# Attention scores from two 12-bit parts in float32r on row tiles, in place of three bf16 parts

## The chip, the cores and the metric

The kernel runs on one core of a Trainium2 chip. The metric is device time in microseconds of one whole execution. It was 4349.06 us before the change (median of three runs, 4347.72 to 4353.2).

## What is computed

Thirty-two batches of 256 tokens with 128 features go through four layers. Each layer has a softmax attention with 16 heads of 8 dimensions (4 in layer 0) over the 256 tokens of its batch, and then a network of its own: in layer 0 a second attention across the heads of each token and eight experts weighted by a gate; in layer 1 a gated network with 384 hidden units and int8-like weights; in layer 2 eight routed experts, the best two of them weighted, and a shared one; in layer 3 one expert chosen for the whole batch. Layers 1 and 3 are causal, and layers 1 to 3 rotate queries and keys. The attention of layer 0, which the scores of this change belong to:

```python
q = (left @ Wq.T).reshape(N, S, H, Dh)
k = (left @ Wk.T).reshape(N, S, H, Dh)
v = (left @ Wv.T).reshape(N, S, H, Dh)
energy = jnp.einsum('nqhd,nkhd->nqkh', q, k)
att = jax.nn.softmax(energy / scale, axis=2)
out = jnp.einsum('nqkh,nkhd->nqhd', att, v)
```

## The kernel before

The layers run one after another, each over all 32 batches, and store their result in DRAM between. Within a layer each engine runs its own program. A step of it (`steps`, `in_order`) works on several batches at once: what stands in `ORDER`, `SCALAR_ORDER`, `VECTOR_ORDER` and `GPSIMD_ORDER` is the order of pieces of one step, written out by hand, for TensorE, ScalarE, VectorE and Pool. A piece of stage A, "high", "rest" or "middle" works two batches ahead, M and T one ahead, E, V and F on the current batch, O and Y on the one before. PSUM has a ring of three tiles of 1024 columns (two banks each), which the pieces A, O, M, E, F, T take in turn: TensorE waits until the tile's last reader (VectorE or ScalarE) is done, fills it, and signals.

Scores have to be exact to float32, so a query and a key are each split into three bf16 parts that add up to it. `high` (L755 and on, ScalarE) rounds to bf16, `remainder` (L923 on, VectorE, L933) subtracts, `middle` (ScalarE, L772) rounds the rest, `lowest` (Pool, L1263) subtracts again. SyncE then copies the parts by DMA (`stack`, L404 and L405) so that the nine products of parts, of 8 dimensions each, lie on the partitions of QS and KS: 72 rows in slots of a grid of 128. One head's scores are then one matmul, with up to 126 rows.

Two kinds of tile are made of them. M tiles (`stage_m`) have queries on partitions and keys along the row, and VectorE takes minus the maximum over the keys (`maxima`, L1010). T0 (`stage_t`) transposes these maxima, ScalarE rounds them to bf16 (L796), VectorE takes what is left (`max_low`, L1017), and two DMAs place both as rows 126 and 127 of QS, where KS holds ones. E tiles (`stage_e`) have keys on partitions and use all 128 rows, so that the maximum is already taken off; ScalarE takes the exponential (L778), and `values` multiplies with V on column tiles of 32 columns, four heads side by side. In causal layers an M or E tile also gets its mask, by bf16 matmuls of an identity with the mask. A step has 32 score matmuls for M and 32 for E: all with 256 moving columns in layers 0 and 2, in 16 tiles; half with 256 and half with 128 columns in layers 1 and 3, in 12 tiles. All matmuls are recorded at L475, transposes at L489, L531, L575 and L578. At the start Pool clears V, three KS and three QS (L1201 to L1210), and TensorE waits for all of it.

```python
"A0 O0 A1 O1 Y M0 E0 M1 E1 M2 E2 V0 V1 M3 E3 M4 E4 V2 V3 M5 E5 F0 V4 V5 F1 T0 A2",      # ORDER[1]
"A0 O0 F0 O1 A1 F1 F2 M0 F3 M1 F4 F5 M2 F6 F7 M3 E0 M4 E1 M5 E2 F8 V0 V1 M6 E3 E4 M7 E5 V2 V3 F9 T0 V4 V5 E6 "
"E7 Y V6 V7 A2",                                                                        # ORDER[2]
```

Of the kernel before, what the change touches and what calls it, by code (L numbers as in the profile page):

```python
# [28 lines left out]
F32 = mybir.dt.float32  # L29
BF16 = mybir.dt.bfloat16  # L30
I32 = mybir.dt.int32
U32 = mybir.dt.uint32
ALU = mybir.AluOpType
# [7 lines left out]
PARTS = 3  # L41
PIECES = 4
SLOTS = PARTS * PARTS
ROW_MAX = P - 2
KM, KE = ROW_MAX, P
# [12 lines left out]
def columns(fields):  # L58
# [50 lines left out]
]  # L109
VECTOR_ORDER = [  # L110
# [5 lines left out]
]  # L116
GPSIMD_ORDER = [
    "base rstd norm products0 x1 products1 inverse_rms lowest values",
    "base rstd norm lowest",
    "base rstd norm lowest",  # L120
    "base rstd norm lowest choose",
# [78 lines left out]
def build(nc, x_in_dram, weights_dram, ints_dram, const_dram, constb_dram, out_dram, layers=LAYERS):  # L200
    with ExitStack() as ctx:
# [33 lines left out]
        B.res = sb("res", [P, 2, S])  # L235
        B.parts = sb("parts", [P, 2, 2, PARTS, S], BF16)
        B.QS = [sb(f"QS{i}", [P, H, S], BF16) for i in range(STACKS)]
        B.KS = [sb(f"KS{i}", [P, H, S], BF16) for i in range(STACKS)]
# [3 lines left out]
        B.nmT = sb("nmT", [H, 2, 2, S], BF16)  # L242
# [5 lines left out]
        B.acc = sb("acc", [P, BLK, D])  # L248
# [6 lines left out]
        B.mix = sb("mix", [P, 2, S])  # L255
# [19 lines left out]
        B.sq, B.mixT, B.x1T, B.sq2 = B.sg[:, 0, 0:S], B.sg[:, 0, S:2 * S], B.sg[:, 1, 0:S], B.sg[:, 1, S:2 * S]  # L275
        B.x1b, B.x1, B.rT = B.rt[:, 0:2, :], B.rt[:, 2, :], B.sg[:, 0, 0:S]
# [16 lines left out]
        for l in range(layers):  # L293
# [16 lines left out]
            L.mid_ready = sem(q + "mid_ready")  # L310
# [11 lines left out]
            if l > 0:  # L322
                L.qk_ready, L.res_ready = sem(q + "qk_ready"), sem(q + "res_ready")
# [43 lines left out]
        vector_program(nc, block, B, layer_state, full, read, c, w_loaded, consts_loaded, constb, constb_ready)  # L367
# [4 lines left out]
def slot_rows(q_part, k_part):  # L372

    first = 32 * q_part + k_part
    return slice(first, first + 4 * HD, 4)


def sync_program(nc, block, B, layer_state, read, dram, const, w_sb, xres, consts_loaded, w_loaded):

    @block.sync  # L380
    def _(sp):
# [11 lines left out]
        for L in layer_state:  # L393
# [7 lines left out]
            def stack(p, t, part):  # L401

                for other in range(PARTS):
                    sp.dma_start(B.QS[t][slot_rows(part, other), :, :], B.parts[:, p, 0, part, :]).then_inc(L.stacked[p], DMA)  # L404
                    sp.dma_start(B.KS[t][slot_rows(other, part), :, :], B.parts[:, p, 1, part, :]).then_inc(L.stacked[p], DMA)  # L405

            def step(n, j):
                if works(n, 2):
# [6 lines left out]
                    sp.wait_ge(L.mid_ready, ready_count)  # L415
                    stack(p, t, 1)
                    sp.wait_ge(L.parts_ready, ready_count)
                    stack(p, t, 2)
                if works(n, 1):
                    read(sp, L, n + 1, "T", 0)  # L420
                    for part in range(2):
                        sp.dma_start(B.QS[(j + 1) % STACKS][ROW_MAX + part:ROW_MAX + part + 1, :, :],
                                     B.nmT[:, (j + 1) % 2, part, :]).then_inc(L.max_placed, DMA)
# [17 lines left out]
def m_tiles(causal):  # L441

    if causal:
        return [(0, 8 * t, 8, P) for t in range(2)] + [(1, 4 * t, 4, S) for t in range(4)]
    return [(b, 4 * t, 4, S) for b in range(BLK) for t in range(4)]


def e_tiles(causal):

    group = lambda j: [4 * i + j for i in range(4)]
    if causal:
        return [(0, group(j), 0, S) for j in range(4)] + [(1, group(j) + group(j + 1), P, P) for j in (0, 2)]
    return [(b, group(j), 0, S) for b in range(BLK) for j in range(4)]


def tensor_program(nc, block, B, layer_state, ring, pOZ, pY, c, ident, identb, cb, consts_loaded, cleared, constb_ready, w_loaded, read):
    @block.tensor
    def _(pe):  # L460
        pe.wait_ge(consts_loaded, 2 * DMA)
        pe.wait_ge(cleared, 2 * STACKS + 3)
        pe.wait_ge(constb_ready, 1)
        for L in layer_state:
# [41 lines left out]
            def stage_m(m, q, s, k):  # L506
                if k == 0:
                    pe.wait_ge(L.stacked[q], SLOTS * DMA * (m + 2 - q))
                b, h0, heads, keys = m_tiles(L.causal)[k]
                tile, filled = take(m, "M", k)  # L510
                per_bank = BANK // keys
                for i in range(heads):
                    at = i * keys
                    if L.causal and i % per_bank == 0:

                        diag = tile[:, at:at + BANK].rearrange("p (h k) -> p h k", k=keys)[:, :, keys - P:keys]
                        for j in range(0, per_bank, 2):
                            mm(diag[:, j:j + 2, :], identb, cb("maskM").rearrange("p (h k) -> p h k", k=P),
                               start=j == 0, stop=False, loose=True)
                    t = mm(tile[:, at:at + keys], B.QS[s][0:KM, h0 + i, b * P:(b + 1) * P],  # L520
                           B.KS[s][0:KM, h0 + i, 0:keys], start=not L.causal, stop=True, loose=L.causal)
# [12 lines left out]
            def stage_e(n, p, s, k):  # L534
# [5 lines left out]
                for i, h in enumerate(heads):  # L540
# [941 lines left out]
```

## Time and profile before

| | before |
|---|---|
| median of three runs | 4349.06 us |
| the profiled execution, its own time | 4354.39 us |
| its span | 4352.6 us |
| granted TensorE clock, mean | 0.944 |
| TensorE busy | 3551.8 us (82%) |
| VectorE busy | 2868.3 us (66%) |
| ScalarE busy | 1898.1 us (44%) |
| Pool busy | 1369.8 us (31%) |
| layer 0, from the busy table by stretches | about 0 to 1395 us |
| layer 1 | about 1395 to 2205 us |
| layer 2 | about 2205 to 3605 us |
| layer 3 | about 3605 to 4353 us |

The span runs from the first to the last instruction of the execution that the profiler took. PE is TensorE's matmuls, PEld its weight loads, which lie beside them, DVE is VectorE, ACT ScalarE. A matmul's record is longer than the time it adds to a stream, since the next one starts before it ends; so the price of one in a stream is read from start to start. A matmul in plain f32 has two records, one in bf16 has one.

### The profile page before, as it was taken

The numbers are of one execution on the slowest core, as the hardware profiler recorded it, in microseconds if no ns is written. First come the engines' busy times: TensorE is split into PE (matmuls) and PEld (weight loads), VectorE is DVE, ScalarE is ACT, GpSimd is POOL, SyncE is SP. The second block draws the span as 40 slices with busy tenths as digits, with TensorE's granted clock in tenths as the row PEclk, the third lists the DMA queues.
The fourth block names the chain that finished last, engine by engine and source line by source line (L and its number), as shares of the span: only waits on it lengthen the run. The fifth ranks groups of instructions, "written<-read, shape, count | busy, mean of one in ns | idle before, by whom it ended". The sixth has DMA issues, their size and how long they took to land. (4 is left out here: it accounts for less than half of the span.)

```text
span 4352.6 us, 83671 instructions
## 1 busy us (share of the span) xinstructions
PE 3551.8 (82%) x29188; PEld 2607.9 (60%) x29188; DVE 2868.3 (66%) x5577; ACT 1898.1 (44%) x2979; POOL 1369.8 (31%) x1549
## 2 busy tenths in 40 slices
PE   3777777676776898898969998988888997999998
PEld 1444444444443676676747776777777775776766
DVE  5887787887873555565546666666656664766765
ACT  1434334433343355555524444443444443655655
POOL 8676676676762211111111010101010101222221
PEclk7899898998998899999979999999999998999999
DMA  2111111111111222222121111111111101222221
GB/s 73 35 35 38 35 38 38 31 41 34 35 36 51 66 66 61 62 65 60 51 72 36 32 39 31 38 32 37 33 33 37 32 23 45 69 70 69 72 68 50
DMA packets 368004, 203.51 MB, mean 47 GB/s; under 512 B 26736, under 2 KB 366832, under 8 KB 367216
## 3 DMA queue, kind: packets, MB, share of 16 engines
q1 hardware_dynamic: 345072, 181.29, 15.0%
q10 hardware_dynamic: 22528, 16.79, 1.3%
q8 instruction: 260, 4.26, 0.4%
q14 instruction: 144, 1.18, 0.1%
HBM read 28.10 MB, written 16.78 MB: 10 GB/s over the span
## 5 line engine op out<-in xcount | busy, mean ns | idle before, releaser
L1010 DVE TENSOR_REDUCE nm<-ring 128x4 f32<-128x1024 f32 (+1 forms) x896 | 1088.7, 1220 | 424.5 <-PE ring L475 412.0
L778 ACT ACTIVATE prob<-ring 128x1024 f32<-128x1024 f32 x896 | 910.8, 1024 | 628.7 <-PE ring L475 620.6
L475 PE MATMUL ring<-KS,QS 126*128 126x256 bf16 x4096 | 620.2, 268 | 228.1 <-DVE nm L1010 176.4
L475 PE MATMUL ring<-QS,KS 128*128 128x256 bf16 (+1 forms) x4096 | 595.9, 262 | 122.6 <-DVE nm L1010 80.0
L475 PEld LDWEIGHTS ring<-KS,QS 126*128 126x128 bf16 x4096 | 370.5, 101 | 415.5 <-DVE nm L1010 230.3
L475 PE MATMUL ring<-xnT,w_even 128*128 128x256 f32 x2304 | 546.8, 388 | 22.9 <-DVE nm L1010 16.6
L475 PE MATMUL ring<-constb_sb 128*128 128x256 bf16 x2048 | 480.9, 276 | 59.4 <-ACT prob L778 36.5
L475 PEld LDWEIGHTS ring<-QS,KS 128*128 128x128 bf16 x4096 | 363.2, 99 | 236.1 <-DVE nm L1010 101.1
L475 PE MATMUL pOZ<-prob,V 128*32 128x256 f32 (+1 forms) x8192 | 497.7, 367 | 3.6 <-ACT prob L778 3.5
L475 PEld LDWEIGHTS ring<-xnT,w_even 128*128 128x128 f32 x2304 | 431.9, 194 | 87.6 <-DVE nm L1010 25.3
L1263 POOL TENSOR_TENSOR parts<-res,parts 128x512 bf16<-128x512 f32 x128 | 148.5, 1160 | 739.1 <-ACT parts L772 739.1
L1222 POOL TENSOR_SCALAR ve<-mv 128x2 f32<-128x2 f32 x128 | 29.4, 230 | 1102.6 <-issue 684.1
L1114 DVE TENSOR_TENSOR g<-ring,sg 128x512 f32<-128x512 f32 (+1 forms) x256 | 168.2, 657 | 257.4 <-ACT sg L811 257.1
L811 ACT ACTIVATE sg<-ring 128x512 f32<-128x512 f32 x320 | 177.5, 555 | 357.5 <-PE ring L475 357.2
L475 PEld LDWEIGHTS pOZ<-prob,V 128*32 128x32 f32 x8192 | 216.5, 112 | 175.9 <-issue 93.5
L1252 POOL TENSOR_TENSOR xb<-x,w_even 128x256 f32<-128x256 f32 x64 | 46.9, 732 | 831.7 <-DVE xo L1152 831.7
L475 PE MATMUL ring<-w_even,sg 128*128 128x512 f32 (+2 forms) x512 | 221.4, 559 | 96.3 <-ACT g L822 96.0
L475 PEld LDWEIGHTS ring<-constb_sb 128*128 128x128 bf16 x2048 | 179.4, 97 | 172.8 <-issue 53.9
L475 PE MATMUL ring<-xnT,w_odd 128*128 128x256 f32 (+1 forms) x960 | 253.3, 402 | 16.1 <-ACT xnT L754 16.0
L475 PE MATMUL ring<-w_even,g 128*128 128x128 f32 x2048 | 247.9, 280 | 1.1 <-ACT prob L778 1.1
L475 PEld LDWEIGHTS ring<-w_even,g 128*128 128x128 f32 x2048 | 236.3, 194 | 19.7 <-issue 13.2
L475 PEld LDWEIGHTS ring<-xnT,w_odd 128*128 128x128 f32 x960 | 181.0, 202 | 53.5 <-ACT xnT L754 17.7
(170 smaller groups left out, 5352.1 us busy)
## 6 DMA issues: line engine op xcount, KB each, us to landing
QS<-parts SPq DMA_DIRECT2D x1152, 64.0 KB
KS<-parts SPq DMA_DIRECT2D x1152, 64.0 KB
xres<-xo SPq DMA_DIRECT2D x96, 128.0 KB, 1.7
x<-xres ACTq DMA_DIRECT2D x96, 128.0 KB, 2.1
x<-x_dram ACTq DMA_DIRECT2D x32, 128.0 KB, 2.1
QS<-nmT SPq DMA_DIRECT2D x256, 8.0 KB, 1.8
out_dram<-xo SPq DMA_DIRECT2D x32, 128.0 KB, 1.8
w_even<-w_dram SPq DMA_DIRECT2D x1, 4038.0 KB, 12.5
```

The costliest lines, as they stand in the source:

```text
L475: return pe.matmul(out, lhsT, rhs, start=start, stop=stop, skip_group_check=loose)
L778: act.activation(B.prob[:, k % PROBS, :], tile[:, :], ACT.Exp, scale=SCALE).then_inc(done, 1)
L811: act.activation(B.sg[:, k % 2, 0:width], tile[:, 0:width], ACT.Silu).then_inc(L.gated, 1)
L1010: dve.tensor_reduce(B.nm[:, b, h0:h0 + heads], tile[:, :].rearrange("p (h k) -> p h k", k=keys), AX.X, ALU.max, negate=True).then_inc(done, 1)
L1114: dve.tensor_tensor(g, tile[:, BANK:BANK + width], B.sg[:, k % 2, 0:width], ALU.mult).then_inc(done, 1)
L1222: pool.tensor_scalar(B.ve[:, :], B.mv[:, :, 1], 1e-5, None, ALU.add).then_inc(L.ln_var, 1)
L1252: t = pool.tensor_tensor(B.xb[:, s, :], B.x[:, s, :], w("bo"), ALU.add)
L1263: pool.tensor_tensor(B.parts[:, q, :, 2, :], B.res[:, :, :], B.parts[:, q, :, 1, :], ALU.subtract)\
```

## The change

Queries and keys are split into two parts of 12 bits each. VectorE clears the low 12 bits with a bitwise AND against a constant -4096 held in SBUF (`high_half`), and the exact rest is the second part: subtracted on Pool in layers 1 to 3 (`low_half`), on VectorE in layer 0. ScalarE's `high`, `middle` and its copy in T0 are gone; VectorE does that AND too. Four products of parts of 8 dimensions make 32 rows. Even heads lie on partitions 0 and on, odd heads on partitions 64 and on, so QS and KS are 8 heads wide in float32, as many bytes as before. Each DMA of `stack` takes every second partition of a part (64 rows of 1024 bytes); there are 16 a batch in place of 18, with 64 KB each as before. The score matmuls read the parts as float32r, with 32 rows (34 in E tiles, with the two rows of the maximum), and alternate between the two halves of the partitions; the even heads write to the first bank of a tile, the odd ones to the second. In causal layers both masks of a tile come first. The heads are dealt out to the tiles anew, and `values` keeps going round its four column tiles. The VectorE piece "split" stands in the place of "rest" in layer 0, ahead of M0 in layer 1, ahead of F1 in layer 2, and ahead of `finish` in layer 3. QS is no longer cleared. `acc` and `mix` share memory with other buffers.

```diff
-PARTS = 3
+PARTS = 2
+GROUPS = 2
+HALF = P // GROUPS
+KEEP = -4096
-SLOTS = PARTS * PARTS
-ROW_MAX = P - 2
+SLOTS = PARTS * PARTS * GROUPS
+ROW_MAX = PARTS * PARTS * HD
...
 VECTOR_ORDER = [
-    "stats O0 A1 M0 rest finish M1 M2 M3 M4 M5 F0 F1 T0 A2",
+    "stats O0 A1 split M0 finish M1 M2 M3 M4 M5 F0 F1 T0 A2",
...
+def slot_rows(group, q_part, k_part):
+
+    first = HALF * group + PARTS * q_part + k_part
+    return slice(first, first + 4 * HD, 4)
+
+def head_rows(h, rows):
+
+    first = HALF * (h % GROUPS)
+    return slice(first, first + rows), h // GROUPS
...
                 for other in range(PARTS):
-                    sp.dma_start(B.QS[t][slot_rows(part, other), :, :], B.parts[:, p, 0, part, :]).then_inc(L.stacked[p], DMA)
-                    sp.dma_start(B.KS[t][slot_rows(other, part), :, :], B.parts[:, p, 1, part, :]).then_inc(L.stacked[p], DMA)
+                    for g in range(GROUPS):
+                        q, k = B.parts[g:P:GROUPS, p, 0, part, :], B.parts[g:P:GROUPS, p, 1, part, :]
+                        sp.dma_start(B.QS[t][slot_rows(g, part, other), :, :], q).then_inc(L.stacked[p], DMA)
+                        sp.dma_start(B.KS[t][slot_rows(g, other, part), :, :], k).then_inc(L.stacked[p], DMA)
...
+def in_turn(heads):
+
+    half = len(heads) // 2
+    return [i for pair in zip(range(half), range(half, len(heads))) for i in pair]
...
-                    t = mm(tile[:, at:at + keys], B.QS[s][0:KM, h0 + i, b * P:(b + 1) * P],
-                           B.KS[s][0:KM, h0 + i, 0:keys], start=not L.causal, stop=True, loose=L.causal)
+                for at in range(0, TILE if L.causal else 0, BANK):
+
+                    diag = tile[:, at:at + BANK].rearrange("p (h k) -> p h k", k=keys)[:, :, keys - P:keys]
+                    for j in range(0, per_bank, 2):
+                        mm(diag[:, j:j + 2, :], identb, cb("maskM").rearrange("p (h k) -> p h k", k=P),
+                           start=j == 0, stop=False, loose=True)
+                for i in in_turn(heads):
+                    rows, j = head_rows(heads[i], ROW_MAX)
+                    t = mm(tile[:, i * keys:(i + 1) * keys], B.QS[s][rows, j, b * P:(b + 1) * P].bitcast(F32R),
+                           B.KS[s][rows, j, 0:keys].bitcast(F32R), start=not L.causal, stop=True, loose=L.causal)
...
+                for i in in_turn(heads):
+                    rows, j = head_rows(heads[i], ROW_MAX + 2)
+                    t = mm(tile[:, i * queries:(i + 1) * queries], B.KS[s][rows, j, b * P:(b + 1) * P].bitcast(F32R),
+                           B.QS[s][rows, j, q0:q0 + queries].bitcast(F32R), start=not L.causal, stop=True, loose=L.causal)
...
-            def remainder(m, q, s):
-
+            def high_half(out, src):
+
+                return dve.tensor_scalar(out.bitcast(I32), src.bitcast(I32), B.keep[0:src.shape[0], 0:1], None, ALU.bitwise_and)
+
+            def split(m, q, s):
+
+                need(dve, L.stacked[q], SLOTS * DMA * (m - q))
                 if L.rope:
-                    src, ready = B.qk[:, :, :], L.res_ready
+                    dve.wait_ge(L.qk_ready, m + 1)
+                    high_half(B.parts[:, q, :, 0, :], B.qk[:, :, :]).then_inc(L.hi_ready, 1)
                 else:
-                    tile, ready = full(dve, L, m, "A", 1)
+                    tile, done = full(dve, L, m, "A", 1)
                     src = tile[:, 0:2 * S].rearrange("p (a t) -> p a t", a=2)
-                dve.wait_ge(L.hi_ready, m + 1)
-                need(dve, L.parts_ready, m)
-                dve.tensor_tensor(B.res[:, :, :], src, B.parts[:, q, :, 0, :], ALU.subtract).then_inc(ready, 1)
+                    high_half(B.parts[:, q, :, 0, :], src).then_inc(L.hi_ready, 1)
+                    dve.wait_ge(L.hi_ready, m + 1)
+                    dve.tensor_tensor(B.parts[:, q, :, 1, :], src, B.parts[:, q, :, 0, :], ALU.subtract).then_inc(done, 1)
...
                 tile, done = full(dve, L, m, "T", 0)
+                need(dve, L.max_placed, 2 * DMA * (m - 1))
+                high_half(B.nmT[:, q, 0, :], tile[0:H, 0:S]).then_inc(L.max_high, 1)
                 dve.wait_ge(L.max_high, m + 1)
...
         for i in range(STACKS):
-            pool.wait_ge(cleared, 2 * i + 1)
+            pool.wait_ge(cleared, i + 1)
             pool.memset(B.KS[i][:, :, :], 1.0).then_inc(cleared, 1)
-            pool.wait_ge(cleared, 2 * i + 2)
-            pool.memset(B.QS[i][:, :, :], 0.0).then_inc(cleared, 1)
-        pool.wait_ge(cleared, 2 * STACKS + 1)
+        pool.wait_ge(cleared, STACKS + 1)
+        pool.memset(B.keep[:, :], KEEP).then_inc(cleared, 1)
+        pool.wait_ge(cleared, STACKS + 2)
...
-            def lowest(m, q, s):
-                pool.wait_ge(L.mid_ready, m + 1)
-                pool.tensor_tensor(B.parts[:, q, :, 2, :], B.res[:, :, :], B.parts[:, q, :, 1, :], ALU.subtract)\
+            def low_half(m, q, s):
+                pool.wait_ge(L.hi_ready, m + 1)
+                pool.tensor_tensor(B.parts[:, q, :, 1, :], B.qk[:, :, :], B.parts[:, q, :, 0, :], ALU.subtract)\
                     .then_inc(L.parts_ready, 1)
```

## Rows read from the trace of the kernel before

**Rows 1.** Busy by stretches: stretch, PE, PEld, DVE, ACT, POOL, clock, DMA, GB/s.

```profile
500.00:600.00 100.00, 76.04 (x535) 47.78 (x533) 81.56 (x114) 39.89 (x78) 68.59 (x71) 0.88 0.14 38
1700.00:1800.00 100.00, 91.45 (x902) 70.44 (x900) 58.80 (x108) 52.68 (x71) 19.20 (x27) 1.00 0.23 63
2400.00:2500.00 100.00, 90.44 (x721) 71.36 (x720) 63.88 (x175) 39.87 (x55) 8.84 (x12) 1.00 0.11 30
3900.00:4000.00 100.00, 94.40 (x979) 72.62 (x978) 70.75 (x162) 58.26 (x86) 27.59 (x40) 1.00 0.26 71
```

**Rows 2.** List of waits, 100 to 1300 us: total us, times, longest.

```profile
PE ring L475 <- DVE nm L1010: 209.8, 142, 3.2
...
DVE nm L1010 <- PE ring L475: 107.8, 87, 2.3
```

**Rows 3.** Timeline of TensorE, layer 1: start, length, engine, line, out<-in.

```profile
1802.61 0.39 PE L475 MATMUL ring<-KS,QS 126*128 126x128 bf16 x4
1802.84 0.38 PE L475 MATMUL ring<-constb_sb 128*128 128x256 bf16 x2
...
1807.69 0.38 PE L475 MATMUL ring<-QS,KS 128*128 128x256 bf16 x2
1808.00 1.07 PE L475 MATMUL pOZ<-prob,V 128*32 128x256 f32 x16
1809.00 0.28 PE L475 MATMUL ring<-constb_sb 128*128 128x256 bf16 x1
```

**Rows 4.** Timeline of TensorE, layer 2.

```profile
2561.28 3.72 PE L475 MATMUL ring<-xnT,w_even 128*128 128x256 f32 x16 [0.54 <-DVE nm L1010]
2564.83 0.60 PE L475 MATMUL ring<-KS,QS 126*128 126x256 bf16 x4
2565.27 2.76 PE L475 MATMUL ring<-xnT,w_even 128*128 128x256 f32 x12
...
2571.74 0.61 PE L475 MATMUL ring<-KS,QS 126*128 126x256 bf16 x4 [1.03 <-ACT prob L778]
```

**Rows 5.** Timeline of TensorE, layer 0: the gate, then an E tile.

```profile
931.33 0.61 PE L475 MATMUL ring<-w_even,sg 128*128 128x8 f32 x4
931.80 0.60 PE L475 MATMUL ring<-QS,KS 128*128 128x256 bf16 x4
```

**Rows 6.** Groups by line and form, weight loads: busy us, mean ns.

```profile
L475 PEld LDWEIGHTS ring<-xnT,w_even 128*128 128x128 f32 x2304 | 431.9, 194 | 87.6 <-DVE nm L1010 25.3 <-ACT xnT L754 7.4 <-DVE gl L945 0.6
...
L475 PEld LDWEIGHTS ring<-QS,KS 128*128 128x128 bf16 x4096 | 363.2, 99 | 236.1 <-DVE nm L1010 101.1 <-DVE acc L1061 49.7 <-issue 40.8
...
L575 PEld LDWEIGHTS ring<-const_sb,oz 128*128 128x128 f32 x512 | 57.4, 146 | 63.3 <-issue 28.3 <-DVE nmT L1017 22.0 <-ACT oz L785 8.8
```

**Rows 7.** Groups by line and form, VectorE.

```profile
L933 DVE TENSOR_TENSOR res<-qk,parts 128x512 f32<-128x512 f32 x96 | 65.8, 685 | 2.8 <-ACT parts L765 2.8
...
L1017 DVE TENSOR_TENSOR nmT<-ring,nmT 16x256 bf16<-16x256 f32 x128 | 52.5, 410 | 60.1 <-ACT nmT L796 60.1
...
L885 DVE TENSOR_SCALAR w_odd<-w_odd 128x1152 f32<-128x1152 int32 x1 | 0.8, 751 | 0.0
```

**Rows 8.** A wait of 1500 to 2100 us, then a record of layer 1.

```profile
PEld ring L489 <- DVE nmT L1017: 16.5, 21, 1.1
...
1819.54 0.41 DVE L1017 TENSOR_TENSOR nmT<-ring,nmT 16x256 bf16<-16x256 f32 x1
```

**Rows 9.** List of waits, 3700 to 4300 us.

```profile
DVE nmT L1017 <- ACT nmT L796: 44.1, 28, 1.6
...
PE ring L575 <- DVE nmT L1017: 10.3, 25, 0.5
```

**Rows 10.** Timeline of the start.

```profile
21.18 3.51 POOL L1206 MEMSET QS<- 128x4096 bf16 x1
...
25.07 2.04 PE L475 MATMUL ring<-w_even 128*128 128x256 f32 x4 [25.07 <-POOL V L1210]
```

More of the change, by code:

```diff
@@ L29 @@
 F32 = mybir.dt.float32
+F32R = mybir.dt.float32r
 BF16 = mybir.dt.bfloat16
@@ L104 @@
 SCALAR_ORDER = [
[4 rows of a table removed]
[4 rows of a table added]
 ]
 VECTOR_ORDER = [
[1 row of a table removed]
[1 row of a table added]
     "mix0 M7 A2 T0",
[3 rows of a table removed]
[3 rows of a table added]
 ]
 GPSIMD_ORDER = [
[L118 to L121, printed above, removed]
+    "base rstd norm products0 x1 products1 inverse_rms values",
+    "base rstd norm low",
+    "base rstd norm low",
+    "base rstd norm low choose",
 ]
@@ L234, in build @@
         B.qk = sb("qk", [P, 2, S])
[L235 to L238, printed above, removed]
+        B.parts = sb("parts", [P, 2, 2, PARTS, S])
+        B.keep = sb("keep", [P, 1], I32)
+        B.QS = [sb(f"QS{i}", [P, H // GROUPS, S]) for i in range(STACKS)]
+        B.KS = [sb(f"KS{i}", [P, H // GROUPS, S]) for i in range(STACKS)]
         B.V = sb("V", [P, 2, BLK, H * 32])
@@ L508, in stage_m @@
                     pe.wait_ge(L.stacked[q], SLOTS * DMA * (m + 2 - q))
-                b, h0, heads, keys = m_tiles(L.causal)[k]
+                b, heads, keys = m_tiles(L.causal)[k]
                 tile, filled = take(m, "M", k)
                 per_bank = BANK // keys
[L512 to L519, printed above, removed]
-                    t = mm(tile[:, at:at + keys], B.QS[s][0:KM, h0 + i, b * P:(b + 1) * P],
-                           B.KS[s][0:KM, h0 + i, 0:keys], start=not L.causal, stop=True, loose=L.causal)
+                for at in range(0, TILE if L.causal else 0, BANK):
[7 more added lines that the diff above has]
+                           B.KS[s][rows, j, 0:keys].bitcast(F32R), start=not L.causal, stop=True, loose=L.causal)
                 t.then_inc(filled, 1)
@@ L557, in values @@
                 prob = B.prob[:, k % PROBS, :]
-                for i, h in enumerate(heads):
+                for i in value_turn(heads):
+                    h = heads[i]
                     g, r = h // 4, h % 4 // 2
@@ L791, in normalised @@
                 act.activation(B.on[:, :], tile[:, 0:S], ACT.Copy).then_inc(done, 1)
-            def maximum_transposed(m, q, s):
-                tile, _ = full(act, L, m, "T", 0)
-                need(act, L.max_placed, 2 * DMA * (m - 1))
-                act.activation(B.nmT[:, q, 0, :], tile[0:H, 0:S], ACT.Copy).then_inc(L.max_high, 1)
             def copy_tile(n, k, dst):
@@ L861, in _, with vector_program @@
             steps(act, in_order(SCALAR_ORDER[l], actions))
-def vector_program(nc, block, B, layer_state, full, read, c, w_loaded, consts_loaded, constb, constb_ready):
+def vector_program(nc, block, B, layer_state, full, read, c, w_loaded, consts_loaded, cleared, constb, constb_ready):
     @block.vector
@@ L1007, in maxima @@
                 for k in ks:
-                    b, h0, heads, keys = m_tiles(L.causal)[k]
+                    b, heads, keys = m_tiles(L.causal)[k]
                     tile, done = full(dve, L, m, "M", k)
-                    dve.tensor_reduce(B.nm[:, b, h0:h0 + heads], tile[:, :].rearrange("p (h k) -> p h k", k=keys),
+                    n = len(heads) // GROUPS
+                    out = B.nm[:, b, :].rearrange("p (g j) -> p g j", g=GROUPS)[:, :, heads[0] // GROUPS:heads[0] // GROUPS + n]
+                    dve.tensor_reduce(out, tile[:, :].rearrange("p (g j k) -> p g j k", g=GROUPS, k=keys),
                                       AX.X, ALU.max, negate=True).then_inc(done, 1)
```

84 lines of the change are left out of this document (35 added, 49 removed), and 14 rows, old and new, of tables (SCALAR_ORDER, VECTOR_ORDER).

## The prediction, made before the changed kernel ran

> **What bounds the kernel now.** I read the busy table by stretches first, to find the four layers and what each waits for. In [rows 1] the four lines stand for layers 0 to 3, which take some 1390, 810, 1400 and 750 us (the table of the section on the profile). Layer 0 has VectorE at 82% and TensorE at 76% with a granted clock of 0.88; the other three have TensorE at 90 to 94% with the clock at 0.98 to 1.00 and VectorE far lower. Then the list of waits: over 1200 us of layer 0 TensorE stands 209.8 us for the maxima of L1010, and VectorE 107.8 us for TensorE [rows 2]. So layer 0 is paced by VectorE's list of work, which is handed back and forth through the ring; layers 1 to 3 are paced by TensorE, with short waits on the ring in the score stretches.
>
> **Price of a score matmul now.** In layer 1 four score matmuls of 128 columns go from 1802.61 to 1802.84, 0.056 us each [rows 3]. In layer 2 four of 256 columns go from 2564.83 to 2565.27, 0.110 us each [rows 4]. A step of layers 0 and 2 has 64 of 256 columns: 7.0 us. A step of layers 1 and 3 has 32 of 256 and 32 of 128: 5.3 us. Layer 1's step is about 24.5 us, layer 3's 22, layer 2's 43, layer 0's 41.
>
> **float32r on row tiles.** No row shows float32r or row tiles, so it is bounded. Below: a two-byte price per pass, with two heads at once on the two halves of the array: 0.055 us for 256 columns, 0.028 for 128. Above: plain f32, whose 256-column matmul is two records of 0.222 us (16 records from 2561.28 to 2564.83 for eight calls [rows 4]), halved by pairing: 0.222 us. A floor of its own is the weight load. The gate's records with 8 columns need 0.117 us each (four from 931.33 to 931.80), where a stream of 8 columns costs nearly nothing: that is a four-byte load of 128 columns, in series [rows 5]. The load records say 99 ns for bf16, 194 for f32 and 146 for the f32 transposes [rows 6]; the transposes are the only four-byte matmuls with one record per call, as I take float32r to be, so I put its load between, nearer 0.06 than 0.117. I take the pair at 0.112 us for either width: 0.056 us a matmul. That is 0.053 saved on each of 256 columns, and nothing on 128. So -3.4 us a step in layers 0 and 2, -1.7 in layers 1 and 3.
>
> The Trainium skill (TensorE: Matmul & The Clock Gate, Weight-path perf modes) says that the fast weight load is on only for types other than FP32; the 0.117 us of [rows 5] against the 0.056 us of a whole bf16 matmul agrees. By that rule alone, with loads one after another, a score matmul would cost about 107 ns at either width (an estimate from that page's columns by 1.2 GHz), and the pairing would save nothing; rival 3 is that case, worked out from rows. The skill's TensorEngine Tiling (Key Properties) says that different tiles load and multiply in parallel, which would give the pair price; no row here shows it for loads on row tiles.
>
> **Changes of tiling.** The values stage is the one that already cuts the array (128 by 32). Around it the trace shows what a change costs: the matmuls at 1807.69 are x2 and last 0.38 us, yet the next record starts at 1808.00. An undisturbed successor starts 0.16 us before the end (2564.83 + 0.60 against 2565.27 [rows 4]), so at 1807.91. And the values end at 1809.07 with the next at 1809.00 [rows 3]. Each way costs 0.09 us. Masks stay bf16 on the whole array. In the causal layers 1 and 3 each of 12 tiles goes mask, scores, mask: 24 changes a step, of which 2 or 3 stand there today ahead of values: 21 new, +1.9 us. In layer 2 the score tiles stand in runs between f32 work. If the 32 rows of a maximum tile are one kind of tiling and the 34 rows of an E tile another, M next to E changes too; counted through the order of layer 2 that is 17 new ones, +1.5 us, and 22 in layer 0. A run also ends on a pair whose second half runs alone, 0.03 to 0.05 us; I take +0.4 us a step for it in layers 1 and 3.
>
> **The vector, scalar and Pool work.** Layers 1 to 3: the subtraction of 685 ns goes to Pool, in the place of one of the same length there; in its place on VectorE comes a bitwise AND of 128x512. Its nearest row is L885, 751 ns for 1152 words from SBUF, which gives 0.34 us; at the price of L933 it is 0.685 [rows 7]. I take 0.4. VectorE has room in these layers. Layer 0: L933 stays and the AND of PSUM is added; between 0.34 and 0.685, and nearer the second, since it reads PSUM, as L1017 does, which takes 410 ns for 256 words, I take 0.65 us. In all layers T0 gains a second VectorE operation of about 0.4 us (L1017 is 410) and loses ScalarE's copy ahead of it. ScalarE loses three copies a step; I cost that at nothing, since its exponentials wait for TensorE, and where TensorE waits for them (1.03 us in [rows 4]) a table load stands ahead of the first one. The wait of the AND on the stacking DMAs of two batches earlier is covered: they are a whole step old by then, and SP issues 16 of 64 KB in place of 18.
>
> **The sum.**
> - Layer 0: VectorE +0.65 and +0.4, less 0.2 of waits for ScalarE: +0.85 us a step, all on the path, x32 = +27. TensorE's 3.4 less 2.0 does not show, because it waits there for VectorE.
> - Layer 1: -1.7 +1.9 +0.4 = +0.6. T0: TensorE's next transposes wait for L1017 21 times in 600 us, 0.8 us each, and VectorE comes to it at 1819.54 [rows 8]. There the AND adds its whole 0.4. Sum +1.0; 0.2 of it falls where TensorE waits anyway. +0.8 x32 = +26.
> - Layer 2: -3.4 +1.5 = -1.9 on TensorE. Nine of the 16 tiles stand in the stretches with ring waits ([rows 4], the third line), which VectorE and ScalarE set. I count under half: -0.7 x32 = -22.
> - Layer 3: +0.6; T0 gains here, since VectorE stands 44.1 us over 28 steps for ScalarE's copy, and of it 0.25 us a step reaches TensorE through L575 [rows 9]: +0.35 x32 = +11.
> - Head: TensorE's first matmul, at 25.07, is released by Pool's last clear [rows 10]. Three of the six big clears go, at 3.51 us each, 10.5. -10.
> Sum +32 us on the 4354.4 us of the profiled execution (span 4352.6). The median of the runs is 4349.1, 5 lower, so 4381: 0.7% slower.
>
> **Rivals.**
> 1. Faster: the change of tiling is hidden for row tiles by other heads' work, or at half of 0.09, and layer 2 is as TensorE-bound as its 90% says. Then layers 1 and 3 stand at -0.6 and -0.9 us a step, layer 2 at -2.5 x0.7 = -1.8, layer 0 at +0.6: -19 -29 -57 +19 -10 = -96, near 4255 to 4290. It decides once a change costs under about 0.06 us. For it: the busy shares of [rows 1]. Against: both sides of every values group in [rows 3] show 0.09. A quarter.
> 2. float32r streams at half the rate of bf16, as each f32 record does (0.222 against 0.110, [rows 4]): the pair saves nothing at 256, and the changes stay. Layers 1 and 3: +2.1 and +1.6 a step, layer 2 +1.0, layer 0 +0.85: +67 +51 +32 +27 -10 = +167, 4516. It does not do what it says then. 0.17.
> 3. Loads in series at 0.117 [rows 5]: nothing at 256, +0.06 x32 = +1.9 us a step at 128 in the causal layers: a further 110 us on rival 2, about 4620. Against: the 146 ns of [rows 6]. 0.13. With full f32 price (0.222) it would be some 5 us more a step everywhere; 0.03.
> A slip of the clock belongs to the slower side: layer 0 has 0.88 at 76% busy, the others about 1.0 [rows 1].
>
> **How the numbers follow.** Forecast 0.42, by itself 4340 to 4430 with the ends of the AND, of the changes (0.06 to 0.12) and of layer 2's share (0 to -1.9). Rival 1 0.25, rival 2 0.17, rival 3 and its worse form 0.16. The range reaches from rival 1 to past rival 2: 4270 to 4560. A measurement of this kernel tells about 0.2% from no change. Faster by more: rival 1 and a little of the forecast, 0.29. Within: 0.08. Slower: 0.63.
>
> **What would show it.** Score records with start to start near 0.056 us in pairs (rivals 2 and 3: 0.107 or more); 0.09 us between the last mask and the first score record; VectorE in layer 0 busier by 1 us a step and that layer longer by 25 us; L489 waiting longer in layer 1 and L575 shorter in layer 3; first matmul near 15 us in place of 25. Layer 2 shorter while 1 and 3 are longer is the pattern of the forecast; all three shorter is rival 1. It would be wrong if float32r has a price per width that no row hints at.

## The result, and the profile after

| | before | after |
|---|---|---|
| median of four runs each | 4349.12 us | 4877.81 us |
| all runs | 4347.7 to 4353.2 | 4858.0 to 4888.4 |
| ratio of the two | | 1.1209 (1.1171 to 1.1246) |
| the profiled execution, its span | 4352.6 us | 4886.6 us |
| granted TensorE clock, mean | 0.944 | 0.808 |

The change makes the kernel 12.1% slower. The forecast was 4381 us with a range of 4270 to 4560: the direction was right, the size missed by 497 us.

The page of the changed kernel, the busy times and the row of the granted clock in 40 slices:

```profile
PE 4186.9 (86%) x29188; PEld 2809.0 (57%) x29188; DVE 2853.9 (58%) x5737; ACT 1720.1 (35%) x2595; POOL 1328.2 (27%) x1515
...
PEclk7777777777777887978979999999998987777777
```

The same clock row of the kernel before:

```profile
PEclk7899898998998899999979999999999998999999
```

VectorE and ScalarE are busy for less time than before. TensorE has as many instructions as before (29188) and is busy 635 us longer. The clock row hints why: 7 where layer 0 stood mostly at 8 and 9, and 7 in the whole of layer 3, where it stood at 9.

The steps make this exact. A step is read from the stores of a layer's result (the record xo<-pY, one a batch): from the third to the 27th of a layer, divided by 24. Those four stretches, one a layer, as the busy table by stretches gives them for TensorE, first before, then after (stretch, length, busy time, clock, DMA, GB/s):

```profile
224.15:1217.51 993.36, 705.33 (x4947) 0.90 0.13 36
1522.17:2092.69 570.52, 514.36 (x5042) 0.99 0.23 63
2417.15:3467.96 1050.81, 941.26 (x7060) 0.99 0.13 35
3744.83:4256.35 511.52, 471.23 (x4851) 0.99 0.26 70
```

```profile
223.86:1308.93 1085.07, 847.72 (x4946) 0.74 0.11 31
1634.09:2336.05 701.96, 643.53 (x5042) 0.83 0.16 47
2687.98:3796.85 1108.87, 1007.32 (x7060) 0.91 0.10 30
4093.28:4762.61 669.33, 641.16 (x4850) 0.74 0.17 50
```

| us a step | layer 0 | layer 1 | layer 2 | layer 3 |
|---|---|---|---|---|
| before | 41.39 | 23.77 | 43.78 | 21.31 |
| after | 45.21 | 29.25 | 46.20 | 27.89 |
| forecast of the difference | +0.85 | +0.8 | -0.7 | +0.35 |
| measured difference | +3.82 | +5.48 | +2.42 | +6.58 |

Times 32 the differences make 586 us, more than the 529 of the medians: the first matmul starts 13 us earlier, and the starts and ends of the layers, which lie outside these stretches, lost less. All four layers are longer, so the pattern of the forecast (layer 2 shorter) does not show in the changed kernel itself.

Layer 3 loses most, with TensorE busy for 96% of the stretch (641.16 of 669.33 us): it hardly waits, it runs slower. The timeline of TensorE in a step of layer 3 after shows the moment:

```profile
4341.18 0.61 PE L501 MATMUL ring<-constb_sb 128*128 128x256 bf16 x4 [0.59 <-DVE nm L1024]
4341.72 0.66 PE L501 MATMUL ring<-KS,QS 32*128 32x128 f32 x8
4342.31 0.39 PE L501 MATMUL ring<-constb_sb 128*128 128x256 bf16 x2
4342.64 0.57 PE L501 MATMUL ring<-QS,KS 34*128 34x256 f32 x4
4343.14 0.60 PE L501 MATMUL ring<-constb_sb 128*128 128x256 bf16 x2
4343.68 0.79 PE L501 MATMUL ring<-KS,QS 32*128 32x256 f32 x4
```

And the table by stretches of 2 us around it, TensorE alone:

```profile
4340.00:4342.00 2.00, 1.41 (x15) 1.00 0.17 46
4342.00:4344.00 2.00, 2.00 (x18) 0.73 0.31 86
4344.00:4346.00 2.00, 2.00 (x14) 0.50 0.25 73
...
4362.00:4364.00 2.00, 2.00 (x18) 0.65 0.10 20
4364.00:4366.00 2.00, 2.00 (x12) 1.00 0.21 65
```

In the midst of a run of score tiles, with no wait but the 0.59 us at its start (e10 below has that too, at full clock), the clock goes from 1.00 to 0.50 of its full speed (2.4 to 1.2 GHz). The same two masks then last 0.60 us where they lasted 0.39. Some 20 us later, after the values and the projections, it is back. The mean of 0.74 over 24 steps says that it is so in most of them. The Trainium skill (TensorE: Matmul & The Clock Gate, Why this matters for your kernels) advises to keep idle gaps between matmul bursts short so as not to lose the clock. The only gap in these rows is the 0.59 us, e10 has it too and keeps the clock, and here the clock falls all the same. One thing that changed is what the score matmuls feed, 32 and 34 rows in place of 126 and 128; the experiments test it against the type and the tiling.

### The profile page after: what moved, and what is told of

Read it like the earlier page. It is cut to its first block and busy times, and to the rows that moved or that the text cites. A ratio compares the mean times of both kernels' runs of the same rounds, so it can differ in the third digit from the quotient of the medians.

```text
span 4886.6 us, 82958 instructions
## 1 busy us (share of the span) xinstructions
PE 4186.9 (86%) x29188; PEld 2809.0 (57%) x29188; DVE 2853.9 (58%) x5737; ACT 1720.1 (35%) x2595; POOL 1328.2 (27%) x1515
## 5 line engine op out<-in xcount | busy, mean ns | idle before, releaser
L501 PE MATMUL ring<-KS,QS 32*128 32x256 f32 x4096 | 561.8, 368 | 141.0 <-DVE nm L1024 80.4
L501 PE MATMUL ring<-QS,KS 34*128 34x256 f32 (+1 forms) x4096 | 566.2, 373 | 118.7 <-DVE nm L1024 74.0
L501 PE MATMUL pOZ<-prob,V 128*32 128x256 f32 (+1 forms) x8192 | 658.0, 458 | 3.1 <-ACT prob L787 3.1
L501 PEld LDWEIGHTS ring<-KS,QS 32*128 32x128 f32 x4096 | 357.7, 221 | 440.5 <-issue 219.0
L501 PEld LDWEIGHTS ring<-QS,KS 34*128 34x128 f32 x4096 | 368.4, 229 | 346.0 <-issue 178.4
L501 PE MATMUL ring<-constb_sb 128*128 128x256 bf16 x2048 | 438.1, 325 | 43.1 <-DVE nm L1024 17.3
L501 PE MATMUL ring<-w_even,sg 128*128 128x512 f32 (+2 forms) x512 | 268.0, 661 | 100.2 <-ACT g L826 100.2
L501 PEld LDWEIGHTS ring<-w_even,g 128*128 128x128 f32 x2048 | 318.5, 249 | 23.7 <-issue 20.1
L501 PE MATMUL ring<-w_even,g 128*128 128x128 f32 x2048 | 330.7, 337 | 1.3 <-ACT prob L787 1.3
L501 PEld LDWEIGHTS ring<-w_even,sg 128*128 128x128 f32 x512 | 124.2, 301 | 218.8 <-issue 107.2
```

The source lines that it names most:

```text
L501: return pe.matmul(out, lhsT, rhs, start=start, stop=stop, skip_group_check=loose)
```

## The experiments

Each has the program of one of the two kernels but for the edit that is shown or told. "Step" and "clock" are read as above, for layers 0 to 3. A time without a ratio is that of one run.

| | us | clock | step | clock by layer |
|---|---|---|---|---|
| before | 4349.1 | 0.944 | 41.39, 23.77, 43.78, 21.31 | 0.90, 0.99, 0.99, 0.99 |
| after | 4877.8 | 0.808 | 45.21, 29.25, 46.20, 27.89 | 0.74, 0.83, 0.91, 0.74 |
| e1_rows62 | 4512.4 | 0.902 | 44.06, 25.15, 44.80, 21.90 | 0.81, 0.99, 0.95, 0.99 |
| e2_full_f32r | 4480.0 | 0.935 | 43.09, 25.46, 43.65, 22.37 | 0.86, 0.99, 1.00, 0.99 |
| e3_bf16_tiles | 4532.5 | 0.850 | 44.81, 24.30, 44.83, 23.09 | 0.73, 0.96, 0.92, 0.87 |
| e4_bf16_66rows | 4461.5 | 0.903 | 43.38, 23.75, 45.36, 21.30 | 0.81, 0.99, 0.95, 0.99 |
| e5_rows40 | 4610.0 | 0.863 | 44.80, 25.75, 44.80, 23.85 | 0.74, 0.96, 0.94, 0.89 |
| e6_no_turns | 4502.9 | 0.906 | 44.22, 25.07, 44.46, 22.15 | 0.80, 0.99, 0.96, 0.99 |
| e7_scalar_round | 4455.1 | 0.908 | 42.95, 24.74, 44.63, 21.97 | 0.82, 0.99, 0.95, 0.99 |
| e8_vector_only | 4423.0 | 0.936 | 43.23, 24.10, 43.59, 21.49 | 0.87, 0.99, 1.00, 1.00 |
| e9_one_half | 5203.8 | 0.816 | 47.51, 31.19, 47.40, 31.20 | 0.72, 0.88, 0.93, 0.77 |
| e10_rows34 | 4684.7 | 0.848 | 44.80, 26.82, 44.82, 24.81 | 0.75, 0.92, 0.94, 0.86 |
| e11_98rows | 4378.9 | 0.931 | 41.53, 23.66, 44.77, 21.28 | 0.88, 0.99, 0.96, 0.99 |
| e12_head | 4338.2 | 0.945 | 41.39, 23.64, 43.67, 21.33 | 0.90, 0.99, 0.99, 0.99 |

### More rows: e1_rows62

The changed kernel, whose score matmuls take nearly the whole half of the array; the added rows of QS hold zeros, so the result is the same. Pool clears QS again at the start for it. M and E tiles, 32 and 34 rows before, are now both of the 64-row kind of tiling, so the changes between them are gone too.

```diff
-ROW_MAX = PARTS * PARTS * HD
+ROW_MAX = HALF - 2
...
             pool.memset(B.KS[i][:, :, :], 1.0).then_inc(cleared, 1)
+            pool.memset(B.QS[i][:, :, :], 0.0)
```

> The changed kernel with 62 rows (64 in E tiles) per head in place of 32 (34): the added rows hold zeros in QS, the two rows of the maximum move to 62 and 63 of each half, and M and E tiles use the same tiling. The granted clock fell from 0.944 to 0.808 with the change, and these theories say why. Rows: matmuls that feed few of the 128 rows count as little work, and the clock falls; then it returns to 0.92 or more here and the time to 4350 to 4450 us. Changes of tiling: the array stands empty at each of them; here only those between M and E go, so the clock stays under 0.85 and the time at 4800 to 4880. Type: float32r itself; clock 0.81, 4870.

4512.4 us, ratio to before 1.037 (1.0353 to 1.0387): 365 of the 529 us are gone, with the same number of TensorE instructions and of columns. Layer 3's clock is back at 0.99 and its step at 21.90; there a mask always stands between M and E, so no change of tiling went. The time lies above the range expected of the rows (4350 to 4450) and far below that of the other two theories: rows of zeros, with the changes between M and E in layers 0 and 2, are worth 7.5% of the changed kernel's time.

### The type on the whole array: e2_full_f32r

The changed kernel with every score matmul on all 128 rows. By that it sums two heads and leaves out the maximum, and the exponential's scale is cut by 64 to hold its values in bounds; KS and QS are cleared to zero.

```diff
-    first = HALF * (h % GROUPS)
-    return slice(first, first + rows), h // GROUPS
+    return slice(0, P), h // GROUPS
```

> The changed kernel with every score matmul over all 128 partitions, so that no score matmul changes the tiling (two heads are summed, the maxima are multiplied by zero and the exponential is scaled down by 64: scores are not those of the reference). Rows and changes of tiling: clock back at 0.92 or more. Type: clock near 0.81. It also prices float32r on the whole array: 0.11 us for 256 columns if it streams as bf16, 0.21 if at half the rate; time 4350 to 4450 in the first case.

4480.0 us, 30 above the range expected, with the clock at 0.935, near the 0.944 of before: float32r on all rows hardly costs clock. Layer by layer (0.86, 0.99, 1.00, 0.99) the clock is that of e8 (0.87, 0.99, 1.00, 1.00), which has VectorE's added work on the bf16 kernel. It costs time where nothing is paired. Timeline of TensorE in layer 2, then in layer 3:

```profile
3016.60 0.74 PE L500 MATMUL ring<-KS,QS 128*128 128x256 f32 x4
3017.18 0.64 PE L500 MATMUL ring<-QS,KS 128*128 128x256 f32 x4
...
4199.40 1.09 PE L500 MATMUL ring<-KS,QS 128*128 128x128 f32 x8
4200.33 0.39 PE L500 MATMUL ring<-constb_sb 128*128 128x256 bf16 x2
```

Four of 256 columns take 0.58 us, 0.145 each, against 0.110 in bf16 [rows 4] and 0.222 for a record of plain f32. Eight of 128 columns, as many columns in all, take 0.93, 0.116 each, against 0.056 in bf16 [rows 3]. So the price goes by the matmul and little by its columns: the four-byte load sets it.

### The tiles in bf16: e3_bf16_tiles

The changed kernel, whose score matmuls read the upper two bytes of the same words on the same 32 and 34 rows, so that the scores are only near the right ones.

```diff
-                    t = mm(tile[:, i * keys:(i + 1) * keys], B.QS[s][rows, j, b * P:(b + 1) * P].bitcast(F32R),
...
+                    t = mm(tile[:, i * keys:(i + 1) * keys], B.QS[s][rows, j, b * P:(b + 1) * P].bitcast(BF16)[:, 1::2],
...
```

(and so for the other three operands)

> The changed kernel with the same rows read as bf16 (the upper halves of the words, so products of rounded parts), on the same row tiles. Rows and changes of tiling: clock 0.79 to 0.83, 4800 to 4900 us. Type: clock back at 0.92 or more, 4350 to 4450.

4532.5 us, clock 0.850, between what the two theories expected. On few rows the type does matter, 345 us of it. A part of that is there at the high clock as well. Timeline of TensorE in layer 1:

```profile
1801.61 0.40 PE L501 MATMUL ring<-KS,QS 32*128 32x128 bf16 x8
1801.94 0.39 PE L501 MATMUL ring<-constb_sb 128*128 128x256 bf16 x2
```

A tile of eight takes 0.33 us where float32r takes 0.59 (below). But bf16 loses the clock too: layer 0 stands at 0.73, as low as with float32r.

### Fewer rows in the kernel before: e4_bf16_66rows and e11_98rows

The cleanest test of the rows: the kernel before in bf16, whole array, no row tiles, no work for VectorE, and one constant changed (98 in place of 66 for e11). It leaves out the products in the other rows and the maximum, and the exponential's scale is cut by 64 in both.

```diff
-KM, KE = ROW_MAX, P
+KM, KE = 66, 66
```

> The kernel before with its bf16 score matmuls over 66 rows in place of 126 and 128, still on the whole array (products and the maximum are left out, the exponential is scaled down by 64). Rows: the clock falls under 0.944, to 0.82 to 0.92, and the time rises to 4400 to 4700. Changes of tiling and type: nothing moves, 0.94 and 4340 to 4360.

> As e4_bf16_66rows (the kernel before on the whole array, clock 0.903, 4462 us), with 98 rows. If rows count in steps of 32 or smoothly, the clock lies between 0.903 and 0.944 and the time between 4349 and 4462 us, near 4400. If only crossing half the array counts, 0.944 and 4350.

4461.5 us with 66 rows, clock 0.903; 4378.9 with 98 rows, clock 0.931; 4349.1 with 126 and 128, clock 0.944. Both lie in the ranges expected of the rows. The 83 us between e4 and e11 are the rows' alone; those between e11 and the kernel before hold the cut scale too. The four stretches of e4:

```profile
230.16:1271.17 1041.01, 799.89 (x4947) 0.81 0.13 35
1583.06:2153.14 570.08, 514.24 (x5043) 0.99 0.23 63
2483.70:3572.41 1088.71, 985.62 (x7060) 0.95 0.12 34
3852.31:4363.41 511.10, 472.26 (x4851) 0.99 0.26 70
```

At the high clock nothing has changed: layers 1 and 3 have the step of before to 0.02 us, and four matmuls of 256 columns take 0.45 us as in [rows 4]. Timeline of TensorE, layer 2 of e4:

```profile
2603.93 0.61 PE L475 MATMUL ring<-KS,QS 66*128 66x256 bf16 x4
2604.38 0.60 PE L475 MATMUL ring<-QS,KS 66*128 66x256 bf16 x4
```

The Trainium skill (TensorE: Matmul & The Clock Gate, Why this matters for your kernels) says that a matmul over 32 rows takes the time of one over 128. These records, of 66 rows, agree as far as they go: 0.45 us for four, as with 126 and 128. Yet the kernel is 112 us longer, since in layers 0 and 2 the whole stream of TensorE's work loses clock (0.90 to 0.81, 0.99 to 0.95).

### How few rows: e5_rows40 and e10_rows34

As e1, with 40 and 42 rows, and with 34 and 36, in M and E tiles.

```diff
-ROW_MAX = PARTS * PARTS * HD
+ROW_MAX = PARTS * PARTS * HD + 8
```

> As e1_rows62, with 40 rows in M tiles and 42 in E tiles in place of 62 and 64: both are one tiling as there, so no change between M and E, but nearly as few rows as the changed kernel. Rows: the clock stays low, 0.80 to 0.84, time 4750 to 4880 us. Changes of tiling between M and E: like e1_rows62, 0.90 and 4510 us.

> As e5_rows40 with 34 rows in M tiles and 36 in E tiles: two rows more than the changed kernel, but M tiles are of the 64-row kind like E tiles. If the number of rows fed sets the clock, it stands at 0.81 to 0.84 and the time at 4750 to 4880 us, near the changed kernel. If M's kind of tiling (32 rows) and the changes between M and E make the step from e5_rows40 (0.863, 4610 us) to the changed kernel (0.808, 4878 us), it stands at 0.85 to 0.865 and 4600 to 4670.

4610.0 and 4684.7 us. Neither lies in a range that was expected: with 40 rows the loss is larger than the changes between M and E alone would leave and smaller than the rows were thought to make it, and with 34 rows it lies between the two. With e1 and the changed kernel this makes a row of 62, 40, 34 and 32 rows in M tiles: 4512, 4610, 4685, 4878 us, clock 0.902, 0.863, 0.848, 0.808. From 34 to 32 is 193 us, far more than two rows' share. With 32 rows the M tiles are of the 32-row kind. That kind costs changes of tiling beside E tiles in layers 0 and 2 (below), but in layers 1 and 3 masks always stand between; there too the step falls from 29.25 to 26.82 and from 27.89 to 24.81, and there the difference is the clock (0.83 to 0.92, 0.74 to 0.86). e10 passes the place of layer 3 shown above at high clock:

```profile
4101.19 0.61 PE L501 MATMUL ring<-constb_sb 128*128 128x256 bf16 x4 [0.59 <-DVE nm L1024]
4101.73 0.66 PE L501 MATMUL ring<-KS,QS 34*128 34x128 f32 x8
...
4103.41 0.50 PE L501 MATMUL ring<-KS,QS 34*128 34x256 f32 x4
4103.84 0.39 PE L501 MATMUL ring<-constb_sb 128*128 128x256 bf16 x2
```

Why the 32-row kind takes so much more clock than two rows would is not settled: no run changed the kind and kept the rows.

### Does the pairing work: e6_no_turns and e9_one_half

Both start from e1. In e6 the heads of a tile come in order, all of one half and then all of the other. In e9 all heads are read from the first half, so nothing can run side by side; odd heads compute with the rows of even ones.

```diff
-    return [i for pair in zip(range(half), range(half, len(heads))) for i in pair]
+    return [*range(len(heads))]
```

```diff
-    first = HALF * (h % GROUPS)
-    return slice(first, first + rows), h // GROUPS
+    return slice(0, rows), h // GROUPS
```

> e1_rows62 with the heads of a tile taken in plain order, all of one half of the partitions and then all of the other, so that neighbours can't run beside each other. If the two halves do run side by side in e1_rows62, a tile of four score matmuls of 256 columns, 0.43 us there at the high clock, takes 0.5 us or more, and layer 3's step goes from 21.9 to 23 us or more. If they don't, nothing changes: 4500 to 4520 us.

> e1_rows62 with every head read from partitions 0 to 63 (odd heads compute with the even heads' rows, so their scores are those of a neighbour): no two score matmuls can lie on different halves. e6_no_turns left a tile at 0.43 us, so the order of the heads does not matter; this tells whether the halves do. If side by side work on two halves is what makes 0.43, a tile of four takes 0.55 us or more and layer 3's step passes 23 us. If it stays at 0.43 us and 4500 us, the halves do nothing.

e6 takes 4502.9 us, no slower than e1: the order within a tile does not matter. e9 takes 5203.8 us, 691 more than e1, though its mean clock is down only to 0.816. Timeline of TensorE in layer 3 of e9:

```profile
4806.16 1.10 PE L500 MATMUL ring<-KS,QS 62*128 62x128 f32 x8
4807.20 0.20 PE L500 MATMUL ring<-w_odd,sel_g 128*1 128x8 f32 x2
```

Eight of 128 columns on one half take 1.04 us, on two halves 0.59 (below), each with the change back. So the halves do load and multiply at the same time, and rivals 2 and 3 fall. The Trainium skill (TensorEngine Tiling, Key Properties) says of tiles that they load and multiply in parallel; these records agree. What the halves do not seem to do is add up for the clock: e7 (below), without VectorE's ANDs like the kernel before, feeds 62 rows in each of two halves and has 0.82, 0.99, 0.95, 0.99; e4 feeds 66 rows once and has 0.81, 0.99, 0.95, 0.99. The two differ in type and order too, so this is a reading of two runs and not a test.

### VectorE's share: e7_scalar_round and e8_vector_only

e7 starts from e1: ScalarE rounds to float32r, at the places where it rounded to bf16 before, and both ANDs leave VectorE.

```diff
+                act.activation(B.parts[:, q, :, 0, :].bitcast(F32R), src, ACT.Copy).then_inc(L.hi_ready, 1)
...
-                    high_half(B.parts[:, q, :, 0, :], src).then_inc(L.hi_ready, 1)
...
-                high_half(B.nmT[:, q, 0, :], tile[0:H, 0:S]).then_inc(L.max_high, 1)
```

e8 is the kernel before with the ANDs added on VectorE, into a buffer that nobody reads, and its `acc` and `mix` in shared memory as in the change.

```diff
+                if not L.rope:
+                    dve.tensor_scalar(B.junk[:, :, :].bitcast(I32), src.bitcast(I32), B.keep[:, 0:1], None, ALU.bitwise_and)
...
+                dve.tensor_scalar(B.junk[0:H, 0, :].bitcast(I32), tile[0:H, 0:S].bitcast(I32), B.keep[0:H, 0:1], None, ALU.bitwise_and)
```

> e1_rows62 with the upper halves made by ScalarE again, by a copy that rounds to float32r, at the places that the kernel before has for its copies; the two ANDs of VectorE go. VectorE's part of the loss: layer 0's step falls from 44.1 us by 0.6 to 1.2, in all 20 to 50 us, to 4460 to 4495. If layer 0 is slower through the clock alone, it stays at 4500 to 4515.

> The kernel before with VectorE's added work alone: an AND of 128x512 in layer 0 and one of 16x256 at each T0, both into a buffer that nobody reads (and acc and mix in shared memory, as in the change). If VectorE paces layer 0: its step goes from 41.4 to 42.3 or more, the clock stays near 0.94, 4375 to 4400 us. If it has room there: 4345 to 4360.

e7: 4455.1 us, ratio to before 1.0246 (1.0224 to 1.0268), 57 less than e1; layer 0's step is 1.11 shorter, layer 1's 0.41. e8: 4423.0 us, ratio 1.0169 (1.0155 to 1.0183), above the 4375 to 4400 expected: the ANDs, with the shared memory, add 74 us to the kernel before, 1.84 us a step in layer 0. Of that some is clock again (0.90 to 0.87); that TensorE loses it by waiting more for VectorE there is likely and was not tested. VectorE's new instructions, groups of the changed kernel:

```profile
L932 DVE TENSOR_SCALAR nmT<-ring,keep 16x256 int32<-16x256 int32 x128 | 59.7, 466 | 44.8 <-PE ring L557 44.6
...
L932 DVE TENSOR_SCALAR parts<-qk,keep 128x512 int32<-128x512 int32 x96 | 46.7, 487 | 9.7
...
L932 DVE TENSOR_SCALAR parts<-ring,keep 128x512 int32<-128x512 int32 x32 | 23.8, 742 | 2.9 <-PE ring L501 2.9
```

### The head alone: e12_head

The kernel before, its six big clears written as four-byte words (0x3F803F80 is two ones in bf16).

```diff
-            pool.memset(B.KS[i][:, :, :], 1.0).then_inc(cleared, 1)
+            pool.memset(B.KS[i][:, :, :].bitcast(I32), 0x3F803F80).then_inc(cleared, 1)
...
-            pool.memset(B.QS[i][:, :, :], 0.0).then_inc(cleared, 1)
+            pool.memset(B.QS[i][:, :, :].bitcast(F32), 0.0).then_inc(cleared, 1)
```

> The kernel before with its six big clears written as 2048 words of four bytes in place of 4096 of two. In the changed kernel three clears of 2048 words took 1.9 us each where one of 4096 takes 3.5, and the first matmul came at 12.0 in place of 25.1 us. Six short clears end near 14 us: first matmul at 14 to 15, the whole 10 us shorter, 4336 to 4342 us. If the start is bound by the loads, under 5 us. This is the one part of the change's gain that can be had alone.

4338.2 us (11 runs), ratio 0.9978 (0.9969 to 0.9987): 10.4 us less than before, and faster than both kernels. A clear of as many bytes lasts 1.80 us in place of 3.51 [rows 10], and the first matmul starts at 14.82. The first of Pool's clears in e12:

```profile
2.60 1.80 POOL L1204 MEMSET KS<- 128x2048 int32 x1
```

## Why the prediction was wrong

**The failed step** is the one that took every duration at the clock of before. A change of it was named in one sentence ("A slip of the clock belongs to the slower side"), with no term in the sum and no price among the rivals. A chain of kernels puts a number on it. Its first line is the rows (and the cut scale of the exponential), its third VectorE's work; the other two hold more than one difference:

| from | to | difference | us |
|---|---|---|---|
| before | e4 | 66 rows, still bf16 on the whole array | +112 |
| e4 | e7 | float32r, two halves, masks first, Pool's part, clears, the exponential's full scale | -6 |
| e7 | e1 | the ANDs on VectorE in place of ScalarE's roundings | +57 |
| e1 | after | 32 and 34 rows in place of 62 and 64, two kinds of tiling in place of one | +365 |

477 of the 529 us come with fewer rows, and the clock falls with them; 193 of the 477 come in the step from 34 rows to 32, where the kind of tiling of the M tiles changes as well and the two were not told apart. (The last line holds the changes between M and E tiles too, which e1 has not; the rows of layer 2 show some four a step that no wait covers, 0.4 us a step. Layers 1 and 3, where no M stands next to an E, have 4.10 and 5.99 us a step of that line, layers 0 and 2 1.15 and 1.40.) The other two lines are what my sum was about: +51, where the sum said +32. That nearness is in part luck. e1, whose rows are near those of e4 and whose clock is the same in every layer, tests the sum at a nearly equal clock. Its steps less those of e4 are +0.68, +1.40, -0.56 and +0.60 us, against the forecast +0.85, +0.8, -0.7 and +0.35: the forecast pattern, with layer 1 short by 0.6. But the forecast of layer 2 held 17 new changes of tiling, eight of them between M and E, which e1 does not have: without these it would have been a larger gain than -0.7, so layer 2 was forecast too well.

**Price of a pair: right in its bounds, short by one load a tile.** Timeline of TensorE, layer 1 after, at high clock:

```profile
2028.59 0.39 PE L501 MATMUL ring<-constb_sb 128*128 128x256 bf16 x2
2028.91 0.50 PE L501 MATMUL ring<-KS,QS 32*128 32x256 f32 x4
2029.34 0.61 PE L501 MATMUL ring<-constb_sb 128*128 128x256 bf16 x4
2029.88 0.66 PE L501 MATMUL ring<-QS,KS 34*128 34x128 f32 x8
2030.47 0.70 PE L501 MATMUL ring<-xnT,w_odd 128*128 128x256 f32 x2
```

Two masks take 0.32 us, 0.22 of columns and 0.10 of a change. The tile of four then takes 0.43: two pairs at 0.11 are 0.22, the change back 0.10, and 0.11 is left. The tile of eight takes 0.59: four pairs 0.44 and the change leave 0.05. The starts of the single records in the trace bear both out: from the first pair to the second it is 0.22 us at 256 columns and 0.16 at 128, and from there on 0.11 from pair to pair at 128, as forecast. What is left is thus the wait of each run's second pair, which I read as a four-byte load that nothing hides. In bf16 on the same tiles (e3) the second pair comes after 0.125 and 0.068 us, so it does belong to the type. e1's 0.31 below, where nothing changes, has 0.09 of it as well. Eight tiles of four and four of eight a step make 1.1 us in layers 1 and 3, for which I had 0.4.

**Change of tiling: right.** 0.10 us against the forecast 0.09. That M next to E is a change too, because 32 and 34 rows are two kinds, is borne out too. Timeline of TensorE in layer 2 after, then of e1, where both are of one kind:

```profile
3019.98 0.50 PE L501 MATMUL ring<-KS,QS 32*128 32x256 f32 x4
3020.41 1.99 PE L501 MATMUL ring<-xnT,w_even 128*128 128x256 f32 x8
...
3030.34 0.50 PE L501 MATMUL ring<-QS,KS 34*128 34x256 f32 x4 [0.21 <-DVE shared L1130]
3030.78 0.50 PE L501 MATMUL ring<-KS,QS 32*128 32x256 f32 x4
```

```profile
2731.96 0.50 PE L501 MATMUL ring<-QS,KS 64*128 64x256 f32 x4 [0.21 <-DVE shared L1130]
2732.27 0.49 PE L501 MATMUL ring<-KS,QS 62*128 62x256 f32 x4
```

0.44 us from tile to tile with a change of kind, 0.31 without. The first pair of rows says more: a tile between f32 work takes 0.43 us, where four bf16 matmuls took 0.44 [rows 4]. So a lone tile gains next to nothing even at high clock, where the prices of the prediction (two pairs and two changes, 0.40) had it gain 0.04.

**VectorE.** The AND from PSUM takes 742 ns (0.65 forecast), from SBUF 487 (0.4), the one of T0 466 (0.4). Layer 0 pays 1.11 us a step for it by e7, not 0.85, and layer 1 0.41, not 0.2. Layer 3 was to gain 0.25 by T0: e7 puts it at 0.07. The lists of waits after, over 24 steps of layer 1 and of layer 3, answer to [rows 8, 9]:

```profile
PEld ring L515 <- DVE nmT L1033: 27.0, 21, 1.4
```

```profile
PE ring L602 <- DVE nmT L1033: 5.3, 15, 0.6
```

In layer 1 the transposes wait 21 times as before, 1.3 us each in place of 0.8: the forecast lengthening. In layer 3 matmuls wait for it 0.22 us a step (5.3 over 24), where [rows 9] has 0.37 (10.3 over 28): 0.15 less, not 0.25, and at another clock than before, where e7's 0.07 is at the same clock.

**Pool, ScalarE, SyncE.** Costed at nothing, and nothing speaks against it: the chain of waits that ends last, of which the page names about half by engine, gave ScalarE 3% before and gives it 1% after, and names Pool in neither. The head came to 12.00 us for the first matmul (15 forecast), released by the weights' DMA:

```profile
2.60 5.76 POOL L1220 MEMSET KS<- 128x2048 f32 x3
...
12.00 2.04 PE L501 MATMUL ring<-w_even 128*128 128x256 f32 x4 [12.00 <-DMA w_even<-w_dram]
```

**The rivals.** Rival 1 needed a change under 0.06 us; it is 0.10. Rivals 2 and 3 needed 0.44 us or more for a tile of two pairs; it takes 0.31 where no change stands beside it (e1), and e9 shows that the pairing makes it so. The range's upper end stood on rival 2 alone. Layer 0 at 0.88 with 76% busy in [rows 1] was a hint that the clock had no room there, and a term for it, however rough, would have moved the range. But layers 1 and 3, at 1.00, gave no such hint and lose most; only a run with fewer rows could have told.

## What to carry to other kernels

A matmul over fewer rows is no cheaper, and on this chip it can be dearer: it may take TensorE's clock from everything around it, so a packing that empties partitions is to be priced at both clocks, by the work that shares the stream and not by its own records. If rows are free, fill them with zeros in one of the two operands, as e1 does. The kernel before had that without intent: its nine products fill 72 of the 126 rows. Ahead of a change like this one, run the kernel before with its row count cut: one constant (and the scale of the exponential) showed 112 us here.

## What the runs showed of the hardware

- The granted clock falls with the rows that a matmul feeds, in bf16 as in float32r: 126 to 128 rows 0.944, 98 rows 0.931, 66 rows 0.903 (bf16, same work and order); 62 rows 0.902, 40 rows 0.863, 34 rows 0.848, 32 rows 0.808 (float32r on halves). It falls with TensorE busy: 96% of layer 3's stretch in the changed kernel, at 0.74. From 34 rows to 32 the kind of tiling changes too.
- Zeros count as rows: e1's added rows meet zeros in QS, and the clock comes back.
- Two halves at work side by side seem to earn no more clock than one stream of as many rows (e7 and e4, layer by layer 0.82 and 0.81, 0.99, 0.95, 0.99).
- Few rows and four-byte words together cost more clock than either: 32 and 34 rows 0.850 in bf16 and 0.808 in float32r, 128 rows 0.944 and 0.935.
- float32r's load records last 201 and 198 ns in e1 and 221 and 229 after, as plain f32's 194 [rows 6], not as the transposes' 146. The matmul has one record a call. Unpaired on the whole array four of 256 columns take 0.58 us and eight of 128 take 0.93 (e2); side by side on two halves a pair takes 0.11 at 128 columns. The first pair of a run is followed later, by 0.22 us at 256 columns and 0.16 at 128.
- A change between whole array and row tiles takes 0.10 us each way at the high clock, and two score tiles of 32 and of 34 rows side by side in layer 2 0.44 us where two of one kind take 0.31.
- Pool's clear is priced by the element, whatever its width: 4096 of two bytes 3.51 us, 2048 of four bytes 1.80.
